# A graph layer's indirect row gathers, with and without a bound on their indices

**Profiler page.** One profiled execution on the slowest core, in us unless ns is written; L12 is line 12 of the kernel. 1 busy time (PEld: TensorE's weight loads), 2 busy tenths in 40 slices (PEclk: granted clock), 3 DMA queues, 4 the chain that ended last, 5 costly groups with the idle time before them and its releaser, 6 DMA issues. The chain is left out here.

```text
span 4274.3 us, 47653 instructions
## 1 busy us (share of the span) xinstructions
PE 3581.6 (84%) x11065; PEld 1634.5 (38%) x11065; DVE 1588.6 (37%) x1883; ACT 927.9 (22%) x1717; POOL 3171.7 (74%) x3348
## 2 busy tenths in 40 slices
PE   7999999999999999998778888888888888888850
PEld 5444444444444444444643333333333333333320
DVE  6444444444444444444522222222222222222224
ACT  3222222222222222222322222222222222222210
POOL 5777777777777777776767777777777777777766
PEclk7555555555555555555855555555555555555555
DMA  4333333333333333333233333333333333333332
GB/s 145 92 91 94 94 90 93 94 90 93 94 91 92 94 94 90 94 94 88 74 78 94 90 93 94 92 92 94 94 90 93 94 91 93 94 91 92 94 81 70
DMA packets 266615, 393.51 MB, mean 92 GB/s; under 512 B 124685, under 2 KB 137412, under 8 KB 266602
## 3 DMA queue, kind: packets, MB, share of 16 engines
q0 software_dynamic: 106432, 163.69, 19.6%
q10 hardware_dynamic: 60226, 159.96, 9.6%
q1 hardware_dynamic: 99944, 69.72, 6.1%
HBM read 223.90 MB, written 169.17 MB: 92 GB/s over the span
## 5 line engine op out<-in xcount | busy, mean ns | idle before, releaser
L362 POOL DMA_INDIRECT rows<-y_table,idx x3126 | 2954.1, 945 | 972.6 <-issue 950.8
L744 DVE TENSOR_TENSOR_SCAN run<-mask_all,run,pair_a 96x512 f32<-96x512 bf16 x780 | 994.7, 1275 | 2488.4 <-PE pair_a L514 2488.4
L514 PE MATMUL pair_a<-ea_sb,w_edge 32*96 32x512 f32 x1564 | 1576.9, 1109 | 0.0
L512 PE MATMUL pair_a<-ident,rows 128*96 128x128 f32 x3126 | 839.6, 424 | 378.3 <-DMA rows<-y_table,idx 370.8
L512 PEld LDWEIGHTS pair_a<-ident,rows 128*96 128x96 f32 x3126 | 500.7, 188 | 1120.8 <-issue 1088.8
L639 ACT ACTIVATE run_rows<-pair_c 128x384 f32<-128x384 f32 (+1 forms) x782 | 383.8, 491 | 2006.6 <-PE pair_c L531 2006.6
L531 PE MATMUL pair_c<-ident,run 96*128 96x96 f32 x3126 | 683.5, 379 | 106.7 <-DVE run L744 106.7
L633 ACT ACTIVATE mask_all<-pair_b 96x512 bf16<-96x512 f32 (+1 forms) x782 | 463.5, 593 | 1076.9 <-PE pair_b L506 1075.9
L531 PEld LDWEIGHTS pair_c<-ident,run 96*128 96x128 f32 x3126 | 484.8, 220 | 511.2 <-issue 303.5
L506 PE MATMUL pair_b<-mask_row,big_row 1*96 1x512 bf16 (+1 forms) x782 | 508.0, 650 | 13.5 <-DMA mask_row<-mask_table 13.5
L514 PEld LDWEIGHTS pair_a<-ea_sb,w_edge 32*96 32x96 f32 x1564 | 305.5, 254 | 279.8 <-issue 279.8
(11 more groups left out here) (79 smaller groups left out, 484.8 us busy)
## 6 DMA issues: line engine op xcount, KB each, us to landing
run_table<-run_rows ACTq DMA_DIRECT2D x392, 384.0 KB, 2.4
rows<-y_table,idx POOLq DMA_INDIRECT x3126, 2.5
ea_sb<-edge_attr_t SPq DMA_DIRECT2D x390, 128.0 KB
idx<-src_tiles SPq DMA_DIRECT2D x392, 4.0 KB, 1.6
mask_row<-mask_table SPq DMA_DIRECT2D x390, 2.0 KB
y_table<-y_sb SPq DMA_DIRECT2D x25, 192.0 KB, 1.9
x_sb<-x_pad SPq DMA_DIRECT2D x12, 384.0 KB, 3.9
y_table<-y_sb ACTq DMA_DIRECT2D x12, 384.0 KB, 2.4
```

Of the source, the lines that this page charges most:

```text
L362: return pool.indirect_dma_start(out=dst, out_offset=None, in_=table, in_offset=bass.IndirectOffsetOnAxis(ap=index, axis=0))
L512: pe.matmul(ps_msg[b][0:D, t * P:(t + 1) * P], rows[s][:, t, :], ident[:], is_transpose=True, start=(t == 0), stop=False)
L514: pe.matmul(ps_msg[b][0:D, 0:w], w_edge[k][s * DE:(s + 1) * DE, :], ea_sb[s * DE:(s + 1) * DE, 0:w], start=False, stop=True).then_inc(m.me ...
L744: dve.tensor_tensor_scan(run[b][:, 0:w], mask_all[b][:, 0:w], ps_msg[b][0:D, 0:w], 0.0 if first else run[1 - b][:, BLOCK - 1:BLOCK], ALU.m ...
```

**Old kernel.**

- time, median of 2 runs: 4272.76 us (4272.71 to 4272.81)
- span of the profiled execution: 4274.3 us
- GpSimd (POOL) busy: 3171.7 us, 74%
- TensorE (PE) busy: 3581.6 us, 84%
- VectorE (DVE) busy: 1588.6 us, 37%
- ScalarE (ACT) busy: 927.9 us, 22%
- row gathers (`rows<-y_table`): 3126, mean 945 ns
- end gathers (`agg<-run_table`): 200, mean 992 ns
- granted TensorE clock through the edge passes: 0.50 of full speed

**Task.**

```python
N, E, D, DE = 12500, 200000, 96, 32          # nodes, edges (sorted by dst), widths

def _egnn_conv(x, src, dst, edge_attr, W_msg, W_edge, W_root, b):
    msg = x[src] @ W_msg + edge_attr @ W_edge
    agg = jax.ops.segment_max(msg, dst, num_segments=x.shape[0])
    agg = jnp.where(jnp.isneginf(agg), 0.0, agg)
    return agg + x @ W_root + b

h = jnp.maximum(_layernorm(x, axis=-1), 0.0)
c1 = jax.nn.leaky_relu(_egnn_conv(h, src, dst, edge_attr, W1_msg, W1_edge, W1_root, b1))
c2 = jax.nn.leaky_relu(_egnn_conv(c1, src, dst, edge_attr, W2_msg, W2_edge, W2_root, b2))
return x + c2
```

**Modification.** Each gather, of rows and of ends, is issued with the table's last row as the bound for its indices, and with the setting that an index over the bound is skipped without an error.

```diff
@@ -360,7 +360,8 @@
         def _(pool):
             def gather(dst, table, index):
                 return pool.indirect_dma_start(out=dst, out_offset=None, in_=table,
-                                               in_offset=bass.IndirectOffsetOnAxis(ap=index, axis=0))
+                                               in_offset=bass.IndirectOffsetOnAxis(ap=index, axis=0),
+                                               bounds_check=table.shape[0] - 1, oob_is_err=False)
```

**After the run.** Slower: a run takes 4.2% more time than it did.

| | before | with the bound |
|---|---|---|
| time, median of 2 runs | 4272.76 us | 4449.12 us (4447.68 to 4450.57) |
| ratio, 95% interval | | 1.0416 [1.0399, 1.0433] |
| span of the profiled execution | 4274.3 us | 4445.7 us |
| GpSimd busy | 3171.7 us | 3347.6 us |

What follows compares the result with a forecast made beforehand. The prediction took GpSimd's gathers to bound both edge passes, 3326 x 1.25 = 4158 of 4274 us. With about 10 ns more a body and the register write hidden, 4273 + 35 = 4308 us, range 4266 to 4490.

Steps and rivals of the forecast that it cites:

- GpSimd's row of gathers: Both edge passes: one gather starts every 1.25 us, 0.94 us busy and 0.30 us gap; 3326 carry 4158 of 4274 us.
- TensorE's idle time in the steady stretch: Edge passes: what ends TensorE's idle time is nearly always a landing gather, so GpSimd is the limit.
- writing the bound to a register ahead of each gather: Gap before each gather: the write should hide, as a semaphore wait, nop and loop end already fit in 0.30 us.
- most likely about 10 ns: Gather body on GpSimd: comparing 128 indices adds 0 to 60 ns to 945 ns; the forecast adds 35 us in all.
- a clear slowdown: Whole kernel: slower by over 2%, chance 0.38; 26 ns more on each gather body are 2%.
- A slower way of writing descriptors: Gather body: testing each index by itself or slower descriptor writing for skipping adds 95 ns, making 4589 us; no separate chance.
- Time to landing: Gather transfers: no index lies over the bound, so the same rows move and landing keeps its 2.5 us.
- TensorE couldn't absorb the cost: Edge passes: TensorE already waits for gathers, so a longer body is all on the path, 33 us per 10 ns.

**Why the prediction was wrong.**

The main cause of the outcome: a gather with a bound keeps GpSimd busy 52 ns longer (997 ns instead of 945 for 128 indices), and the 3326 gathers run one behind the other on GpSimd for nearly the whole length. The 3126 row gathers became 161.3 us longer together and the 200 gathers at the end of each layer 14.5 us, 175.8 of the 176.4 us that the kernel lost. It took 4449.12 us instead of 4272.76, a ratio of 1.0416 [1.0399, 1.0433].

- **What bounds the kernel.** The prediction took GpSimd's row of gathers, one per 1.25 us, as the limit, though TensorE shows the larger busy share (84% against 74%). This was right. The gap between gathers stayed at 0.30 us and the pace became 1.30 us. With the bound on the 1563 row gathers of layer 1 alone the kernel took 4353.3 us beside 4270.9, 82.5 us more, where 1563 x 52.5 ns give 82 us, and both bodies stood in one trace, 998 ns with the bound and 943 ns without. In six kernels in which the gathers' bodies changed, from 151 us less in total to 227 us more, the span moved by the same amount within 5 us. One reading on the way was too strong: that TensorE's idle time in the steady stretch is nearly always ended by a landing gather. In 1000 us of layer 1 it is (91.7 of 94.3 us), but in 1000 us of layer 2, where the instructions in that argument come from, 93.1 of 148.6 us are, and 53.8 us are ended by VectorE's scan. The outcome didn't hang on it, since GpSimd's own gap never changed.
- **What the register write costs.** The prediction said that writing the bound to a register ahead of each gather would hide, since semaphore waits, a nop and a loop end already fit into the gap of 0.30 us. The conclusion was right: after the change the trace has 3326 writes of 29 ns each, and with the bound held in registers written once at the start those writes were gone and the kernel still took 4459.6 us beside 4279.2 (ratio 1.0424 [1.0407, 1.0441]). The reason was another than the one argued. The writes don't stand in the gap in front of their gather: they run ahead of it by 9.5 us in the median, seven or eight gathers, some during bodies and some between them. A kernel written to make the writes without the bound ran without any writes and tested nothing.
- **What the bound adds to the body: the step that failed.** The prediction said "most likely about 10 ns", 35 us in all, and so 4308 us and more likely than not a time within 2%. (Its own 10 ns give 33 us, not 35.) The body grew by 52 ns, five times that. It lay inside the 0 to 60 ns that the prediction allowed, and 4449 us inside its range of 4266 to 4490, but a clear slowdown had a chance of only 0.38 beside 0.55 for a time within 2%. The mechanism was the one named, a longer body with every nanosecond of it on the path; the term of the sum was mis-sized. No row before had a price for it, and the 10 ns stood for comparisons of the 128 indices alone. The runs show more than that: with only 32 indices a gather the bound still added 41 ns (912 against 871), and with 64 it added 36 (946 against 910), each from one execution. So most of the 52 ns doesn't go by the number of indices between 32 and 128. What the fixed part is made of stays open.
- **What the skip costs.** A slower way of writing descriptors for the sake of skipping was named as the way to a clear slowdown, with 95 ns as its price. The cost didn't go away with the skip: with the bound kept and an error in place of the skip the body was longer still (1012 ns), and the kernel took 4505.7 us beside 4279.2 (ratio 1.0527 [1.0509, 1.0544]). No run shows whether the part that both have in common is all of the 52 ns.
- **Transfers and TensorE.** Time to landing was said to stay at 2.5 us; it is 2.6 us, counted from the start of the body, which is itself 0.05 us longer, and the same rows move. TensorE couldn't absorb the cost, as predicted: its busy time stayed (3581.6 and 3586.1 us), and before the step that needs the gathered rows its waits went from 370.8 to 445.0 us where a gather came last and from 7.5 to 94.1 us where VectorE's scan did.

The Trainium skill, GPSIMD Engine Reference, section 4 (When to use GPSIMD), says that when a kernel issues a DMA through GpSimd, a pair of its cores generates the read and the write descriptors and rings the doorbells, in software. The trace agrees with a cost that lies in that software, though it can't show what the software does: the 52 ns are in GpSimd's own instruction, 945 to 997 ns, and the gathers landed 2.5 and 2.6 us after that instruction's start.

What stays open: what takes the 36 to 41 ns that a bound costs even with 32 or 64 indices, what takes the 15 ns more of the error setting, and how the cost grows between 64 and 128 indices.

**What to carry to other kernels.**

Where hundreds or thousands of indirect gathers follow each other on GpSimd with a constant short gap, count them and treat each nanosecond of the body as time of the kernel; here 26 ns a gather would already be 86 us, 2%. A bound on the indices isn't free even if no index is ever over it: leave it out where the indices are known to be in range, and if it is needed, the skip was cheaper here than the error (ratios 1.042 and 1.053 to the kernel before). Writing the bound's register once instead of before every gather brought nothing here (1.0424 beside 1.0416): in a stream of gathers like this one the writes run several gathers ahead.

**What the runs showed of the hardware.**

- A bound adds 52 ns to a gather of 128 rows of 384 bytes (945 to 997 ns), and a bound with the error setting adds 67 ns (1012 ns). With 64 and 32 rows a bound with the skip adds 36 and 41 ns.
- GpSimd's register writes run ahead of the gathers that they are for, by 9.5 us in the median (seven or eight gathers, 3326 writes), and taking them out doesn't shorten the kernel.
- The body of a gather goes only weakly by its rows, between 32 and 128. Without a bound it took 945 ns with 128 rows, 910 ns with 64 and 871 ns with 32: a quarter of the rows for 92% of the time on GpSimd. With the same gap of 0.30 us at all three sizes, a gather of 32 rows still starts only every 1.17 us, against 1.25 us with 128.
